# A state space layer's gate product, moved from VectorE to GpSimd

**Profile.** The page is one execution under the profiler, slowest core; times in us unless marked ns, Lnnn a source line. Parts: engine busy times, 40 slices in busy tenths (PEclk is TensorE's granted clock), DMA queues, the critical chain, the costliest instruction groups (busy, mean ns, idle before and its releaser), DMA issues.

```text
span 926.6 us, 10331 instructions
## 1 busy us (share of the span) xinstructions
PE 853.8 (92%) x4264; PEld 390.3 (42%) x4264; DVE 516.6 (56%) x714; ACT 454.4 (49%) x679; POOL 49.3 (5%) x41
## 2 busy tenths in 40 slices
PE   5999999989999999988899998999888999888987
PEld 2545444443524444544224334234456434544342
DVE  3378999732523012154835326359859586994442
ACT  3685222535254225335253442758875468752624
POOL 1000000200000000002200000000012000210000
PEclk9998999999999999997899999999989999999999
DMA  7000300000000000030000000000000000000011
GB/s 285 1 1 1 136 0 1 0 2 1 1 1 1 0 0 1 0 135 1 1 0 1 1 1 2 1 1 0 1 1 1 1 0 1 1 1 1 2 46 46
DMA packets 3005, 15.61 MB, mean 17 GB/s; under 512 B 656, under 2 KB 912, under 8 KB 2320
## 3 DMA queue, kind: packets, MB, share of 16 engines
q1 hardware_dynamic: 2816, 12.88, 3.6%
q0 software_dynamic: 144, 2.10, 0.6%
HBM read 12.87 MB, written 2.10 MB: 16 GB/s over the span
## 4 chain that ended last, share of the span: by engine, by line
PE 72%; ACT 14%; DVE 10%; DMA 2%; issue 1%; SPq 0%; POOL 0%; DVEq 0%; ACTq 0%
PE ps L413 71%; ACT AR L641 3%; DVE VB L655 3%; DMA WA<-in_m 2%; ACT AR L1865 2%; ACT AR L1855 1%; DVE AR L2162 1%; ACT AR L1559 1%; DVE AR L671 1%; ACT AR L1831 1%; ACT AR L646 1%; ACT AR L644 1%; DVE AR L503 1%; ACT AR L1848 1%; ACT AR L1861 0%
## 5 line engine op out<-in xcount | busy, mean ns | idle before, releaser
L413 PE MATMUL ps<-AR,WA 128*128 128x512 f32 (+2 forms) x780 | 339.2, 596 | 8.0 <-DVE AR L2395 3.6
L413 PEld LDWEIGHTS ps<-AR,WA 128*128 128x128 f32 (+2 forms) x780 | 143.3, 189 | 189.8 <-issue 173.7
L413 PE MATMUL ps<-AR,CN 128*128 128x512 f32 (+3 forms) x320 | 111.2, 599 | 4.7 <-DVE AR L506 1.9
L413 PE MATMUL ps<-AR 128*64 128x128 f32 (+5 forms) x680 | 99.6, 416 | 8.5 <-ACT AR L1865 2.0
L671 DVE TENSOR_TENSOR AR<-ps,AR 128x512 f32<-128x512 f32 x24 | 16.6, 691 | 102.9 <-ACT AR L646 102.9
L413 PEld LDWEIGHTS ps<-AR 128*64 128x64 f32 (+4 forms) x680 | 52.5, 164 | 47.4 <-issue 22.0
L641 ACT ACTIVATE AR<-ps 77x2048 f32<-77x2048 f32 x24 | 44.0, 1868 | 43.9 <-PE ps L413 32.8
L413 PEld LDWEIGHTS ps<-AR,CN 128*128 128x128 f32 (+2 forms) x320 | 38.2, 159 | 55.8 <-issue 38.6
L655 DVE TENSOR_REDUCE VB<-ps 128x16 f32<-128x1232 f32 x32 | 44.9, 1438 | 27.9 <-PE ps L413 27.1
L413 PE MATMUL ps<-KB,WA 128*128 128x512 f32 (+1 forms) x120 | 53.1, 610 | 0.9 <-ACT AR L1848 0.9
L2292 DVE SCALAR_TENSOR_TENSOR AR<-AR,VC 128x512 f32<-128x512 f32 x72 | 50.6, 748 | 5.3 <-ACT AR L1789 4.4
(11 more groups left out here) (334 smaller groups left out, 1089.1 us busy)
## 6 DMA issues: line engine op xcount, KB each, us to landing
WA<-in_m SPq DMA_DIRECT2D x1, 2856.0 KB, 9.8
WA<-in_m SPq DMA_DIRECT2D x1, 2560.0 KB, 15.6
X<-in_xT POOLq DMA_DIRECT2D x1, 2048.0 KB, 9.3
WA<-in_m SPq DMA_DIRECT2D x1, 2048.0 KB, 9.3
out<-X SPq DMA_DIRECT2D x4, 512.0 KB, 3.1
WB<-in_m SPq DMA_DIRECT2D x1, 1024.0 KB, 4.8
AR<-in_rows SPq DMA_DIRECT2D x1, 640.0 KB, 10.0
WA<-in_m SPq DMA_DIRECT2D x1, 512.0 KB, 16.4
```

Of the source, the lines that this page charges most:

```text
L413: return nc.tensor.matmul(out, lhsT, rhs, start=first, stop=last)
```

**Old kernel.**

- measured time: 928.04 us (927.23 to 929.67)
- span of the profiled execution: 926.6 us
- TensorE (PE) busy: 853.8 us, 92%
- VectorE (DVE) busy: 516.6 us, 56%
- ScalarE (ACT) busy: 454.4 us, 49%
- GpSimd (POOL) busy: 49.3 us, 5%
- gate product L2395: 16 times, 691 ns median
- dt product L809 on GpSimd: 16 times, 1040 to 1376 ns

**Computes.**

```python
z = zxbcdt[..., :D_INNER]                      # D_INNER = 512
xBC = silu(conv)                               # xh (8 heads x 64), Bm (128), Cm (128)
decay = exp(dt * A);  dbx = dt[..., None] * xh
def step(h, inp):
    dec, u, bt, ct = inp
    h = h * dec[:, :, None, None] + u[..., None] * bt[:, None, None, :]
    y = einsum('bhpn,bn->bhp', h, ct)
    return (h, y)
y = ys + D_skip[None, None, :, None] * xh
u = _rms(y.reshape(b, L, D_INNER) * silu(z), gnorm_w)
return resid + u @ out_proj_w
```

**Patch.** GpSimd takes the gate product of each chunk, in its own loop over the pieces. A new semaphore (yd) tells it that VectorE's skip sum is done; y7, which others wait for, is now raised by GpSimd. Since GpSimd now reads the tile YT, VectorE waits for the previous chunk's y7 before it writes YT again.

```diff
@@ gpsimd
                     nc.gpsimd.tensor_tensor(h3(WX[b]), h3(XT[b]), bc(WM[:, s, 32 * q:32 * q + HM], PD, 2), ALU.mult).then_inc(sem(of("wx", b)), 1)
+                elif piece == "s3":
+                    gated = ZF[b][:, :, s * P:(s + 1) * P]
+                    pool.wait_ge(*after(of("yd", b), 4 * j + s + 1))
+                    nc.gpsimd.tensor_tensor(gated, YT[b].rearrange("p (c n) -> p c n", c=4), gated, ALU.mult).then_inc(sem(of("y7", b)), 1)
@@ vector, s2
                     dve.wait_ge(*after(of("y2_mm", b), n + 1))
+                    if n:
+                        dve.wait_ge(*after(of("y7", b), n))
                     ch.link(TT(c3d(YT[b]), c3d(bank(b, 3)), EF[b][:, :, sub], ALU.mult))
@@ vector, s3
                         ins = STT(out=yc, in0=CV[b][:, c, sub], scalar=v("dskip", c), in1=yc, op0=ALU.mult, op1=ALU.add)
-                    ch.link(ins)
-                    TT(ZF[b][:, :, sub], c3d(YT[b]), ZF[b][:, :, sub], ALU.mult).then_inc(sem(of("y7", b)), 1)
+                    ins.then_inc(sem(of("yd", b)), 1)
```

**After the run.** Run time went up by 0.69%.

The changed kernel takes 934.12 us (median of 4 runs, 932.68 to 935.33) against 928.29 us for the kernel before, a ratio of 1.0069 (95% interval 1.0052 to 1.0086): slower by 0.0069 x 928.29 = 6.4 us (4.8 to 8.0). The forecast was 930.4 us with a range of 928.4 to 933.0, so the time lies outside it, on the side that the forecast leaned to.

The account below looks back on a forecast made before the run. The prediction took TensorE and ScalarE's loop of 10.15 us per pair of chunks as the bound, with VectorE nearly as full. It summed 928.04 + 1.5 (third loop) + 0.9 (product before projections) = 930.4 us, range 928.4 to 933.0.

Parts of the forecast that it names:

- the side that the forecast leaned to: Whole kernel: chances were faster 0.08, same 0.49, slower 0.43, with 930.8 us as the bound for slower.
- Relief of VectorE: Pair of chunks: taking 2 x 0.69 us from VectorE frees an engine that ties; the pair stays at about 10.15 us.
- TensorE and ScalarE's loop: Steady path: TensorE's 3.92 us plus ScalarE's exponentials and eight decay copies make the whole period, 10.15 us.
- A third loop through GpSimd's queue: Chunk 1's product precedes the next dt product: 10.25 to 10.6 us, at three transitions per half, 0.6 to 2.4 us.
- The GpSimd terms: In the third loop: gate product estimated at 1.2 us on GpSimd, dt product at 1.04 to 1.37 us.
- The state matmul: TensorE's part of the third loop, after the dt product and handoffs: estimated at 0.9 us.
- VectorE's stretch: In the third loop: state add to end of skip sums, less one product, 6.9 us by the earlier timeline.
- the tie: Per pair of chunks: TensorE and ScalarE's loop at 10.15 us against VectorE's ops at 10.2 us.
- 0.45 us a half for the slower product ahead of the projection: End of each half: chunk 0's product, on the chain before the output projection, takes 1.2 us against 0.70; 0.9 us altogether.
- The strongest way out: Chunk 1's first matmuls, waiting 0.75 us for VectorE, hold ScalarE: six transitions give back up to 0.69 us each; 925 us.
- 1.5 + 0.9: Terms added to 928.04 us: 1.5 for the third loop, 0.9 for the later product at both halves' ends.

**Why the prediction was wrong: the right loop, sized too short, and no term for the clock.**

The main cause of the loss, half of it, is a loop that the change closes through GpSimd's queue. GpSimd now multiplies sequence 1's chunk with the gate before it multiplies sequence 0's next chunk with dt, so TensorE's next state matmul, which needs the dt product, waits for a gate product that waits for VectorE's skip sums (the four instructions that add the skip term). The loop takes 10.64 us a pair of chunks where the kernel before took 10.16, in three transitions of each of two halves: 2.9 us. With the two products swapped in the queue, and nothing else, the period fell back to 10.16 us, though the measured time, 933.5 us, did not fall, as that kernel ran at lower clocks. Where the last chunk's products of each half stayed on VectorE, and so nothing came late at the projections, the same swap took the kernel from 934.24 to 928.13 us, level with the kernel before. A further 1.2 us is the slower product ahead of the two output projections, and the rest, 1.5 us in the profiled execution, a lower TensorE clock.

- **"Relief of VectorE is worth nothing, because TensorE and ScalarE's loop of 10.15 us ties with it": right.** With the gate product left out of six of the eight chunks of each sequence, on any engine, the period stayed at 10.16 us and the time was level, ratio 0.9998 (0.9980 to 1.0016). VectorE was not quite as full as the predicted 10.2 us: the spans added up there overlap, and it was busy for 9.85 of 10.16 us.
- **"A third loop through GpSimd's queue, 10.25 to 10.6 us, 0.6 to 2.4 us in all": the mechanism was right, the size too small.** It measured 10.64 us and 2.9 us. The GpSimd terms were put a little high (1.09 + 1.01 us measured, 1.2 + 1.04 to 1.37 predicted). The state matmul was put at 0.9 us and took 1.14. The step that failed is VectorE's stretch, from its state add to the end of the skip sums, put at 6.9 us from the rows of before: it took 7.21, because GpSimd's product of sequence 0 now overlaps VectorE's skip sums of sequence 1 and stops the first of them until it ends (0.86 us for an instruction of 0.35 us; all four 1.65 us where they had taken 1.21). With sequence 0's gate product left out, GpSimd's order kept and the last chunk of each half on VectorE, the skip sums took 1.14 us, the period 10.16 us, and the loss was gone (ratio 1.0003, 0.9979 to 1.0028). So the stop is no side effect: it is what lifts the loop over the tie. The prediction took the durations of VectorE's instructions over as they stood beside another pattern of GpSimd work. The trace of the kernel before held the warning: its dt products took 1.37 us where they started during VectorE's gate product and 1.04 us elsewhere, and with the gate product left out all of them took 1.04.
- **"0.45 us a half for the slower product ahead of the projection": right in kind, 0.62 us measured.** The prediction's own terms, 1.2 against 0.70 us, give 0.50. The product took 1.27 us with 0.07 us to start; with the two products swapped in the queue, where the loop costs nothing, 0.62 and 0.60 us a half were still there. All eight gate products of sequence 0 took 1.26 to 1.27 us and all eight of sequence 1 took 1.09; the long ones run beside VectorE's work on sequence 1, but that this is what lengthens them is not shown. With the swap and the last chunk's products left on VectorE, these 0.6 us went too, and the kernel was level with the one before (ratio 1.0002, 0.9987 to 1.0016).
- **No term for TensorE's clock: this step was missing.** The idle ahead of the output projection grew from 1.81 to 2.76 us, and the granted clock of the first projection fell from 1.00 to 0.67, which is part of it at 1.2 GHz in place of 2.4: 5.40 us for eight matmuls that take 3.70. With two matmuls that nobody reads put into that idle, both projections ran at the full clock in the profiled execution, the mean clock was 0.978 or more in all ten runs where it had been 0.974 to 0.977, and the ratio fell from 1.0069 to 1.0025 (1.0002 to 1.0047), with the loop and the slower product still in place. The Trainium skill (TensorE: Matmul & The Clock Gate, "What's actually happening") says that the gate follows how busy TensorE has been of late; these rows agree, but idle is not the only thing that goes before a fall: with the two products swapped in the queue, sixteen matmuls took 8.83 us in place of 7.13, with the same 0.19 us of idle ahead of them as in the kernel before.
- **The strongest way out, 925 us if the wait of TensorE's first matmuls of sequence 1's chunk for VectorE held ScalarE: it did not happen.** That wait of 0.75 us did vanish (in the changed kernel those matmuls start with no idle before them), and it gave nothing back.

The sum as measured in the profiled execution: 2.9 (loop) + 1.2 (late product ahead of the projections) + 1.5 (clock) = 5.6, of 5.8 us of span. The forecast's 1.5 + 0.9 had no third term, and that term alone is larger than the 1.1 us by which the time passed its upper bound of 933.0.

What stays open is how the clock falls are spread over the runs. The kernel with the two products swapped in GpSimd's queue had the lowest clocks of all (0.967 to 0.983 in ten runs, against 0.971 to 0.983 and nearly always 0.978 or more in 25 runs of the kernel before), with falls also at places that its edit does not touch, such as 764 to 785 us. Its time, 933.5 us against 926.85, is thus not explained by its chunks, which cost 1.2 us; why its clock fell more often was not found. The cause of the 1.27 us of sequence 0's gate product is open too.

**What to carry to other kernels.**

Before an operation is given to an idle engine, read that engine's program order: an item inserted into the queue delays the next one, and if that one feeds the bottleneck, a free engine becomes a link of the loop. Place the new item behind what others wait for, not where the source code happens to yield it. And do not carry durations of VectorE over unchanged when GpSimd's work moves beside them; check each two-input instruction that will overlap, and check how long TensorE will stand idle, as its clock is a cost of its own.

**What the runs showed of the hardware that was not expected.**

- A VectorE instruction with two SBUF inputs that starts during a GpSimd two-input product ends only shortly after that product: 699.28 to 700.14 us, for a sum of 0.35, against a product that ended at 700.00. When GpSimd ran two products in a row, the first two sums were held, the second for 1.13 us, and the four took 2.44 us in place of 1.14. It goes the other way too: GpSimd's dt product took 1.37 us where it started during VectorE's gate product, and 1.04 us once that was left out. VectorE's instructions with one input in PSUM were not lengthened beside such a product (in the changed kernel L2382: 1.20 us against 1.21 before; L2395: 0.68 against 0.68).
- Idle stretches of TensorE of 2.14, 2.43 and 2.76 us were each followed by a projection at the lower clock in one of the two halves of a profiled execution, and not in the other; those of 1.81 us (four kernels) and 0.85 us by none. These are one or two cases each, and one fall came with 0.19 us of idle ahead of it. Each slow projection took 5.40 us in place of 3.70, which is more than three turns of the lengthened loop cost (1.44 us).
